# Scatter order in a fused transformer kernel: one wait taken out, two scatter steps moved later

## The edit

In `place0` of GpSimd, the wait for a TensorE count ahead of each pair of scatters is taken out; it applied to group 1 alone. In the schedule of group 0, the last two positions of `place0(0)` go from 0.52 and 0.54 to 0.85 and 0.9. The first five of the 13 steps scatter nothing on GpSimd, so the last two positions hold the last four of its 16 scatters, and they now stand behind all of `norm(7)`, whose positions are 0.52, 0.55, 0.56, 0.75 and 0.78. The other engines do nothing in those last steps.

```diff
--- before.py
+++ after.py
@@ -2306,8 +2306,6 @@
                     w.wait_ge(*route_.at("p0", g, "slot", b))
                     w.wait_ge(*normed.at(4 + b))
                     for t in range(4):
-
-                        w.wait_ge(*(e0.at("u", 9 + 3 * (4 * (b % 2) + t) // 2) if g else (None, 0)))
                         for n in range(2):
                             c = 8 * b + 4 * n + t
                             e.indirect_dma_start(d0[g], bass.IndirectOffsetOnAxis(ap=ints[:, c:c + 1], axis=0),
@@ -2623,7 +2621,7 @@
                   (norm(5), [0.01, 0.06, 0.07, 0.2, 0.25]), (gate(0), gate_at(0.03, 0.9)), (gate(1), gate_at(0.51, 0.85)))
             hook("l0f0")
             hook("banks", [1, 4, 5, 6, 7])
-            weave((place0(0), [0.0, 0.02, 0.06, 0.1, 0.12, 0.13, 0.2, 0.27, 0.34, 0.41, 0.48, 0.52, 0.54]),
+            weave((place0(0), [0.0, 0.02, 0.06, 0.1, 0.12, 0.13, 0.2, 0.27, 0.34, 0.41, 0.48, 0.85, 0.9]),
                   (tail(3), [0.04 + 0.05 * n for n in range(9)]), (norm(6), [0.03, 0.06, 0.065, 0.18, 0.2]), (gate(2), gate_at(0.35)),
                   (shared(0), [0.05, 0.12, 0.22]), (shared(1), [0.28, 0.38, 0.6]), (norm(7), [0.52, 0.55, 0.56, 0.75, 0.78]))
             tiles = experts0()
```

## What the kernel has to compute

```python
gates = jax.nn.sigmoid(xf @ Wg)                       # xf: 2048 x 128, Wg: 128 x 8
vals, idx = jax.lax.top_k(gates, 2)
vals = vals / vals.sum(axis=-1, keepdims=True)
w = jnp.zeros((T, E), x.dtype).at[jnp.arange(T)[:, None], idx].add(vals)
shared = jax.nn.silu(xf @ Ws1) * (xf @ Ws3) @ Ws2
h = jax.nn.silu(jnp.einsum('td,edf->tef', xf, We1)) * jnp.einsum('td,edf->tef', xf, We3)
routed = jnp.einsum('tef,efd,te->td', h, We2, w)
out = (shared + routed) / 3
```

## Where the time went without the edit

| what | value |
|---|---|
| time of the profiled execution | 1152.5 us |
| its span | 1150.7 us |
| TensorE busy | 915.5 us (80%) |
| VectorE busy | 608.8 us (53%) |
| ScalarE busy | 437.4 us (38%) |
| GpSimd busy | 226.0 us (20%) |
| scatters of group 0 start | 147.41 to 166.77 us |
| first transpose of an expert tile (TensorE, L756) | 177.10 us |
| scatters of group 1 start | 208.12 to 234.24 us |
| first result gather starts | 253.36 us |
| granted TensorE clock, 170 to 180 us | 0.50 |
| granted TensorE clock, 220 to 230, 230 to 240, 240 to 250 us | 1.00, 0.86, 0.80 |

### Its profile

How to read it: one execution, slowest core, us unless ns; L and a number is a source line. 1 busy time by engine, 2 the same in 40 slices (tenths; PEclk the granted TensorE clock), 3 DMA queues, 4 the chain that set the end, 5 groups by cost and what they waited for, 6 DMA issues and landing times.

```text
span 1150.7 us, 15397 instructions
## 1 busy us (share of the span) xinstructions
PE 915.5 (80%) x5738; PEld 502.8 (44%) x5738; DVE 608.8 (53%) x1629; ACT 437.4 (38%) x750; POOL 226.0 (20%) x226
## 2 busy tenths in 40 slices
PE   4788867986756767489499889877889889887988
PEld 2335444653423333357257434433334334344666
DVE  4455645433545443435453454538777777773544
ACT  2343414331333213011132233334777667665233
POOL 1100050424061111325221110101010000200444
PEclk7799887988988776589688899987999999899989
DMA  9800011122047000130100100000000000102120
GB/s 282 294 13 1 1 55 37 53 79 64 28 124 222 25 14 18 43 88 25 57 2 8 37 1 1 1 1 1 1 1 1 2 1 2 39 1 70 42 88 15
DMA packets 43248, 52.87 MB, mean 46 GB/s; under 512 B 6078, under 2 KB 32830, under 8 KB 42488
## 3 DMA queue, kind: packets, MB, share of 16 engines
q1 hardware_dynamic: 37864, 42.61, 12.1%
q0 software_dynamic: 5312, 9.29, 2.5%
HBM read 37.45 MB, written 23.26 MB: 53 GB/s over the span
## 4 chain that ended last, share of the span: by engine, by line
PE 59%; DVE 21%; issue 9%; ACT 5%; POOL 2%; DMA 2%; another core or an unknown queue 2%; SPq 1%; POOLq 0%; DVEq 0%; ACTq 0%
PE PS L182 51%; DVE KB L2022 4%; DVE KB L1624 3%; PE PS L659 2%; DVE Ht L1538 1%; DVE st L1525 1%; PE PS L1136 1%; DVE ON L1691 1%; POOL ve L2216 1%; DVE OT L1666 1%; POOL dbuf L2243 1%; ACT KB L1432 1%; PE PS L778 1%; PE PS L571 1%
## 5 line engine op out<-in xcount | busy, mean ns | idle before, releaser
L2022 DVE TENSOR_REDUCE KB<-PS 128x2 fp32r<-128x1024 f32 x128 | 154.5, 1221 | 47.5 <-PE PS L182 44.3
L1286 ACT ACTIVATE PT<-PS 77x512 f32<-77x512 f32 x192 | 98.3, 591 | 178.7 <-PE PS L182 178.6
L182 PE MATMUL PS<-CX 32*77 32x512 f32 (+2 forms) x896 | 123.4, 556 | 17.2 <-DVE OT L1666 6.8
L2216 POOL TENSOR_TENSOR ve<-ve,nh 128x4 f32<-128x4 f32 x40 | 41.0, 1024 | 461.7 <-DVE ve L1533 460.1
L1624 DVE TENSOR_REDUCE KB<-PS 128x16 fp32r<-128x1232 f32 x48 | 69.1, 1440 | 71.2 <-PE PS L182 71.2
L182 PE MATMUL PS<-RA,RB 128*128 x152 | 87.6, 660 | 9.7 <-issue 5.0
L1452 ACT ACTIVATE PT<-PS 128x1024 f32<-128x1024 f32 x74 | 75.6, 1024 | 36.4 <-PE PS L182 33.2
L182 PE MATMUL PS<-QB,KB 64*128 64x512 f32 x256 | 59.0, 459 | 21.6 <-DVE KB L2022 19.1
L182 PEld LDWEIGHTS PS<-CX 32*128 32x128 f32 (+1 forms) x896 | 48.2, 190 | 58.7 <-DVE OT L1666 15.3
L182 PE MATMUL PS<-KB,QB 64*128 64x512 f32 x256 | 66.2, 520 | 4.6 <-DVE KB L2022 2.6
L182 PE MATMUL PS<-PT,VB 77*32 77x512 f32 x384 | 56.4, 663 | 15.4 <-issue 8.8
(11 more groups left out here) (318 smaller groups left out, 1631.8 us busy)
## 6 DMA issues: line engine op xcount, KB each, us to landing
d<-d SPq DMA_DIRECT2D x2, 1472.0 KB, 10.4
dbuf<-in_c_fill SPq DMA_DIRECT2D x1, 2580.0 KB, 21.5
RB<-d SPq DMA_DIRECT2D x10, 256.0 KB
o<-CX SPq DMA_DIRECT2D x10, 256.0 KB, 2.4
RA<-in_l_w SPq DMA_DIRECT2D x1, 2304.0 KB, 11.0
RB<-d SPq DMA_DIRECT2D x4, 514.0 KB
d<-OT SPq DMA_DIRECT2D x2, 1024.0 KB, 7.0
RB<-in_l_w SPq DMA_DIRECT2D x1, 2048.0 KB
```

The costliest lines, as they stand in the source:

```text
L182: return e.matmul(o, l, r, start=first, stop=last, skip_group_check=True)
L1286: e.activation(slot[s][0:NK, :], PS[0:NK, 4 + j, :], ACT.Exp, bias=0.0, scale=a.scale).then_inc(*expd(i, r, j))
L2022: e.tensor_reduce(o, PS[:, k:k + 2, :], AX, ALU.max).then_inc(*rmax("s", s, t, p2))
L2216: e.tensor_tensor(ve[:, 8 * par + 4:8 * par + 8], ve[:, 8 * par:8 * par + 4], nh[:, :], ALU.pow).then_inc(*rstd(*key))
```

## On the chip

Change in run time: +0.82%.

The changed kernel took 1160.65 us against 1152.75 us for the kernel before (medians of 17 executions of each, ratio 1.0082, 95% interval 1.0053 to 1.011). It is 7.9 us slower, where 2 us faster had been forecast.

The account below looks back on a forecast made before the run. The prediction took TensorE to bound the stage, except at two seams where it waits for scattered rows. Terms of 6 us gained and 4 us lost made 2 us faster: 1150.5 us, range 1142 to 1160 us.

Parts of the forecast that it names:

- The gain of 6 us from the removed wait: Before group 1's tiles: unpaced scatters end near 222 us, fetch off the path; 4.2 us idle plus about 2 us clock.
- The 2 us for the clock: After TensorE's idle time before group 1's tiles: about 2 us gained, as the clock there was lower (0.86 and 0.80).
- The loss of 4 us from the moved steps: Before group 0's tiles: its last four scatters follow the power operation; between 2 and 5 us lost, 4 likeliest.
- hopeful case: Before group 0's tiles: if the burst causes VectorE's standstill, a shorter one frees it 5 us earlier; loss some 2.4 us.
- The worst case of 7.3 us: Before group 0's tiles: if VectorE resumes no sooner, the fetch ends at 184.4 us, 7.3 us behind the 177.1 us before.
- The other-side case: Group 1's unpaced burst of 16 stalls an engine 5 to 10 us, plus 7.3 us lost before group 0: about 1161 us.
- the first seam: The point before group 0's tiles where TensorE waits for scattered rows; 2 to 5 us lost there, at worst 7.3 us.

## Afterwards

### Why the prediction was wrong

**The main cause.** The forecast was 2 us faster and the kernel came out 7.9 us slower (ratio 1.0082, interval 1.0053 to 1.011), because of the wait that was taken out. Without it GpSimd issues its 16 scatters of group 1 back to back, every 1.28 us, while the expert tiles of group 0 run. From about the fourth scatter on, what TensorE signals reaches ScalarE and VectorE 3.4 to 13.6 us late, at every step of a tile pipeline in which each step waits for such a signal. Four tiles that had taken 6.9 us took 23.5 us. Taking out the wait alone made the kernel 1.010 times as slow (interval 1.0069 to 1.0131); keeping it out but breaking the burst into four, four and eight brought the time back to 0.9984 of before (interval 0.9958 to 1.001). With two bursts of eight the ratio was 1.0058 (interval 1.0023 to 1.0093).

**What the waits were taken for.** The prediction read the pacing wait as a mere delay of the scatters. It was also what kept them from following each other without a gap: with it, they ran as eight, four and four, and signals over 2 us late came only near the end of the eight. Transposes that ended at 214.6 us were copied by ScalarE at 216.77 us, 2.2 us late, and others that ended at 214.8 us by VectorE at 218.21 us, 3.4 us late.

**The gain of 6 us from the removed wait: right in mechanism and near in size.** The scatters ended early, the fetch of group 1's first rows left the chain, and TensorE's idle 4.19 us there vanished; the stretch from group 0's last quad to group 1's first fell from 14.0 to 8.7 us, that is by 5.3 us, against 4.2 us forecast. The 2 us for the clock came too: the quad behind it took 7.7 us at a granted clock of 0.71 in the kernel before and takes 5.5 us at 1.00 now, 2.2 us less.

**The loss of 4 us from the moved steps: the mechanism held, and the term was mis-sized.** Moving the last four scatters of group 0 behind the power operation, with the pacing wait kept, cost 0.7 us at the first expert tile and nothing measurable in all (ratio 1.0008, interval 0.9982 to 1.0034). The reasoning that a shorter burst would let VectorE resume sooner was right: counted from the first scatter, it resumed 5.6 us sooner, where the prediction had 5 us as its hopeful case and carried a loss of 2 to 5 us in the sum. The worst case of 7.3 us was also 1 us too long, as it counted the 2.24 us of landing from the end of the last scatter, while that row starts with the scatter: 7.3 - 1.0 - 5.6 is the 0.7 us measured.

**The step that failed: the sum had no term for the new burst.** The kernel before showed a stall of 9.84 us in its chain (VectorE idle for 9.23 us) under its only burst of 16 scatters, which ended when the burst landed, and the prediction used it to price the shortened burst of group 0. The removed wait made a second burst of 16, over a stretch where TensorE was busy throughout, and for that one the stall was put into the sentence on the other side, as something outside the sum. One cause was counted where it helped and not where it hurt. The sum with its own figures, 5 to 10 us more, is 3 to 8 us slower, which holds the measured 7.9 us. That price was itself too low, as 16.6 us were lost in one quad of tiles. Against it stand 1.2 us in the quad behind it and the gain from the removed wait, 5.3 and 2.2 us.

The other-side case named the right mechanism and gave 1161 us, next to the 1160.65 us measured. That it comes so close is in part luck: it had 7.3 us for the first seam, where the run measured 0.7 us, and 5 to 10 us for the stall.

**What stays open.** Why scatter instructions on GpSimd hold back TensorE's signals is not shown. Nor is it shown whether the matmuls end late or their signals travel late, as the matmuls' ends in the profile are modelled. The Trainium skill, "Perfetto Trace Analysis", section "Summary: the profiler window per engine type", says likewise that a matmul's reported end is an estimate; nothing in these traces tells the two apart. The bytes are excluded: with nearly all rows dropped, and 0.00 MB instead of 0.43 MB in 8 us, the waits were 6.5 and 8.6 us long and the time 1.0074 times that of before. The number of rows in a scatter is excluded as well: with half of them the first signal was late after the same four scatters, and one wait was 17.49 us long (one execution). Their packets are not excluded: 8 us of the run held 224 of them in both kernels, against 202 with full rows.

The Trainium skill, "DMA: Bandwidth & Descriptors", section "SWDGE vs HWDGE vs iDMA", says that GpSimd's cores write the descriptors of such transfers into rings in SBUF. No run here shows where they are written. That the dropped rows still gave as many packets, at 0.97 us of GpSimd for each scatter, is compatible with descriptors being written for all of them, and does not show it.

### What to carry to other kernels

A wait that seems only to delay can be what spreads out a row of GpSimd's DMAs. Before taking it out, look for the longest back-to-back run of such instructions elsewhere in the trace, gathers as well as scatters, and see what the other engines did under it; if a wait there ends by nothing that the trace names, put that price on every run that the edit will create. Here, beside the expert tiles, TensorE's signals were at most 1.4 us late under runs of four, up to 4.6 us under runs of eight and up to 14.9 us under runs of sixteen. And pair each wait with the product that it is for before reading how late a signal was, as the last one that ended before the wait need not be that product.

### What the runs showed of the hardware

Under a long run of indirect DMAs from GpSimd (0.97 us each, 0.30 us apart), a signal from TensorE can reach another engine late by 14.9 us (with half of the rows, a product ended at 208.6 us, and ScalarE started on it at 223.44 us; with full rows, 213.6 and 227.16 us), while those from ScalarE and VectorE still arrive within 0.1 us. The late signals come in the order of the program. In the runs of sixteen over the tiles they begin about 4 us into the run, and the last is out 2.6 to 3.8 us after its end. It happens with full rows, with half of the rows and with nearly no bytes moved. It had been in the kernel before as well: under its 16 scatters of group 0, where VectorE was idle for 9.23 us until 170.31 us (the piece of 9.84 us in the chain), and under a run of 14 gathers, where a product that ended at 266.0 us was taken up at 268.45 us.
